# Attention's next rows turned outside TensorE, and MLP norms moved by a step, in a one-core transformer block

**Trace summary.** The page is one execution under the profiler, slowest core; times in us unless marked ns, Lnnn a source line. Parts: engine busy times, 40 slices in busy tenths (PEclk is TensorE's granted clock), DMA queues, the critical chain, the costliest instruction groups (busy, mean ns, idle before and its releaser), DMA issues.

```text
span 1570.4 us, 25642 instructions
## 1 busy us (share of the span) xinstructions
PE 1537.3 (98%) x8104; PEld 1321.5 (84%) x8104; DVE 1079.8 (69%) x3116; ACT 985.6 (63%) x2449; POOL 713.4 (45%) x1069
## 2 busy tenths in 40 slices
PE   7999999999999999999999999999999999999998
PEld 5888888888888888888888888887787787877887
DVE  5666777777777677677777776757657666665765
ACT  6887777767777777777777776744444444444443
POOL 6773455444454555445445544533333333333333
PEclk9999999999999999999999999999999999999999
DMA  4653444444444444444444456573121121111101
GB/s 139 193 165 109 137 152 136 141 154 145 139 147 145 146 142 146 136 155 137 144 143 151 136 164 201 175 256 94 55 67 54 41 67 51 58 54 54 54 28 40
DMA packets 173415, 190.48 MB, mean 121 GB/s; under 512 B 17888, under 2 KB 143840, under 8 KB 173280
## 3 DMA queue, kind: packets, MB, share of 16 engines
q1 hardware_dynamic: 173280, 188.84, 37.6%
HBM read 105.93 MB, written 82.84 MB: 120 GB/s over the span
## 4 chain that ended last, share of the span: by engine, by line
PE 80%; DMA 6%; DVE 5%; ACT 3%; SPq 2%; POOL 1%; issue 1%; DVEq 0%; ACTq 0%
PE fbank L788 14%; PE fbank L790 14%; PE fbank L789 14%; PE obank L788 6%; PE obank L790 6%; PE obank L789 6%; PE ubank L788 4%; PE ubank L790 4%; PE ubank L789 4%; PE ubank L813 3%; PE fbank L891 3%; DMA turned_scratch<-turned 2%; DMA back<-given_scratch 1%; DMA given_scratch<-back 1%; DMA back<-turned_scratch 1%
## 5 line engine op out<-in xcount | busy, mean ns | idle before, releaser
L1366 POOL TENSOR_TENSOR pT_lo<-back,pT_hi 128x512 fp32r<-128x512 f32 x128 | 165.8, 1295 | 285.1 <-ACT pT_hi L742 285.1
L788 PE MATMUL fbank<-xnT_hi,wqk_hi 128*128 128x512 f32 x640 | 250.3, 391 | 1.1 <-DVE xnT_lo L964 1.1
L789 PE MATMUL fbank<-xnT_lo,wqk_hi 128*128 128x512 f32 x640 | 249.8, 390 | 0.0
L790 PE MATMUL fbank<-xnT_hi,wqk_lo 128*128 128x512 f32 x640 | 249.7, 390 | 0.0
L1328 POOL TENSOR_SCALAR probs<-probs,rsum 128x128 f32<-128x128 f32 (+1 forms) x512 | 210.5, 430 | 14.1 <-DVE rsum L987 9.1
L685 ACT ACTIVATE w_raw<-fbank 128x512 f32<-128x512 f32 x128 | 76.3, 596 | 180.4 <-PE fbank L790 180.3
L979 DVE CUSTOM_DVE_ANT_0 probs<-ubank,mask 128x128 f32<-128x128 f32 (+1 forms) x512 | 156.3, 356 | 30.5 <-PE ubank L790 27.0
L1346 POOL TENSOR_TENSOR v_lo<-probs,v_hi 128x512 fp32r<-128x512 f32 x64 | 83.1, 1298 | 180.7 <-ACT v_hi L694 180.7
L655 ACT ACTIVATE zT_hi<-fbank,bias_v 128x512 fp32r<-128x512 f32 x128 | 87.6, 685 | 119.3 <-PE fbank L891 119.3
L1102 DVE SCALAR_TENSOR_TENSOR probs<-w_raw,fbank 128x512 f32<-128x512 f32 x128 | 88.1, 688 | 98.0 <-ACT w_raw L689 83.3
L790 PEld LDWEIGHTS fbank<-xnT_hi,wqk_lo 128*128 128x128 f32 x640 | 120.6, 188 | 25.3
(11 more groups left out here) (166 smaller groups left out, 4501.1 us busy)
## 6 DMA issues: line engine op xcount, KB each, us to landing
turned_scratch<-turned SPq DMA_DIRECT2D x128, 384.0 KB, 2.5
back<-turned_scratch SPq DMA_DIRECT2D x512, 96.0 KB, 2.2
w_raw<-in_w_pairs SPq DMA_DIRECT2D x28, 256.0 KB, 3.1
w_hi_scratch<-w_hi SPq DMA_DIRECT2D x48, 128.0 KB, 2.0
w_lo_scratch<-w SPq DMA_DIRECT2D x48, 128.0 KB, 2.0
x_res<-in_x SPq DMA_DIRECT2D x16, 256.0 KB, 3.0
wqk_hi<-w_hi_scratch SPq DMA_DIRECT2D x16, 256.0 KB, 5.2
wqk_lo<-w_lo_scratch SPq DMA_DIRECT2D x16, 256.0 KB, 5.5
```

Source lines behind the costliest of these rows:

```text
L788: nc.tensor.matmul(out, a[0], b[0], start=start, stop=False, skip_group_check=skip)
L789: nc.tensor.matmul(out, a[0], b[1], start=False, stop=False, skip_group_check=skip)
L790: return nc.tensor.matmul(out, a[1], b[0], start=False, stop=stop, skip_group_check=skip)
L1366: pool.tensor_tensor(lo[:].rearrange("p u b (a j) -> p (u b) a j", j=32), mem.back[m % 2][:, :, 0:2].rearrange("p a u b j -> p (u b) a j") ...
```

**Old kernel.**

| | before |
|---|---|
| time, median of 3 (lowest to highest) | 1574.11 us (1573.72 to 1574.72) |
| the profiled execution's own time; its span | 1572.23 us; 1570.4 us |
| TensorE busy | 1537.3 us (98%) |
| VectorE, ScalarE, GpSimd busy | 1079.8 (69%), 985.6 (63%), 713.4 us (45%) |
| mean share of the DMA engines, main queue | 37.6% |
| granted clock of TensorE, all 40 slices | 9 tenths or more |
| L807, transposes of the next rows, x64 | 283 ns each, 10.1 us busy |
| TensorE's waits at the start, for VectorE's standardised rows and their split | 6.2, 1.1, 1.1 us |
| first standardising on VectorE (L1122), longest of 4 | 1.36 us |
| VectorE block transpose of 128x256 (L1225) | 403 ns |

**Computes.**

```python
x = x + _layernorm(attn(_layernorm(x), W_Q, W_K, W_V, W_O, b_Q, b_K, b_V, b_O))
x = x + _layernorm(ffn(_layernorm(x), gate/up/down, packed 4-bit codes and scales))
# attn: 16 heads of 128, causal softmax(q k^T / sqrt(128)) v, then W_O, summed over the heads
# ffn:  gate = x Wg^T; up = x Wu^T; inter = gelu_tanh(gate) * up; out = inter Wd^T   (2048 wide)
```

**Patch.** The next chunk's rows are turned by four block transposes on VectorE (into the memory of `stream`) after head 8's sums, sent to DRAM and fetched back by SyncE in step 9 (step 13 in the first chunk), and split straight from `x_in` in step 14, ahead of that step's `T` on VectorE. TensorE's transposes and their two PSUM banks are gone. The pieces of the attention output's norm and the residual's load move to other steps. In the MLP the output's statistics are asked for at m = 4 and not m = 3 (13 and not 12 in the first chunk), and the next input's norm is packed into m = 9 to 11. At the start, TensorE multiplies constants 9, 3 and 4 times around the first transposes, and GpSimd begins its weight splits only when all first rows are standardised.

```diff
@@ -70,7 +70,7 @@
 RAW = 2
 FB, UB = 3, 3
 W4_SLOTS = [1, 5, 7, 9, 11, 13, 15]
-X1_ROOTS, NEXT_ROOTS, FIRST_NEXT_ROOTS = 10, 5, 9
+X1_ROOTS, NEXT_ROOTS, FIRST_NEXT_ROOTS = 11, 5, 9
 
 
 class Tally:
...
@@ -112,11 +113,9 @@
         return [("q", 2), ("k", 2), *values[2:], ("T", 1), ("pT", 0), ("scores", 2)]
     plan = [("q", n + 1), ("k", n + 1), ("T", n)]
     if n % HEADS == HEADS - 2:
-        plan += [("xT", 0)]
+        plan.insert(2, ("next", n // HEADS + 1))
     if n > 2:
         plan += [("out", n - 3)]
-    if n % HEADS == HEADS - 2:
-        plan += [("xT", 1)]
     if n > 1:
         plan += [("z", n - 2)]
     plan += [("pT", n - 1), ("scores", n + 1)]
...
@@ -491,7 +493,7 @@
     def next_x(c, i):
 
         if c:
-            sp.wait_ge(s.full, nth(("xT", c, KT - 1)))
+            sp.wait_ge(s.next_lo, KT * c)
         else:
             sp.wait_ge(s.first_xn, TT)
         if c == NCH - 1:
...
@@ -554,6 +556,18 @@
         for a in range(4):
             sp.dma_start(view[32 * a:32 * a + 32].rearrange("p k t h j -> p k (t h j)"),
                          given_v[:, :, a].rearrange("k i c -> i k c")).then_inc(s.given_back, 16)
+
+    def turn_next(c):
+
+        sp.wait_ge(s.next_turned, 2 * c + 2)
+        if c:
+            sp.wait_ge(s.next_back, 64 * c)
+        sp.dma_start(rows_v.rearrange("a i k c -> (a i) k c"),
+                     mem.next_turned.rearrange("p k t r i -> p k (t r i)")).then_inc(s.next_sent, 16)
+        sp.wait_ge(s.next_sent, 16 * (c + 1))
+        for k in range(4):
+            sp.dma_start(mem.rows_back[32 * k:32 * k + 32].rearrange("p a t r i -> p a (t r i)"),
+                         rows_v[:, :, k].rearrange("a i c -> i a c")).then_inc(s.next_back, 16)
 
     for t in range(TT):
         sp.dma_start(mem.x_in[:, t:t + 1], x_v[:, t:t + 1, :]).then_inc(s.first_x[t], 16)
...
@@ -575,6 +589,8 @@
         fetch(n)
         if c and j == 5:
             turn_given(c - 1)
+        elif j == (9 if c else 13):
+            turn_next(c)
         if n == HEADS - 1:
             w4_load(0)
         done = piece_of_step(n - 1) if n else None
...
@@ -586,8 +602,8 @@
         for i in range(2):
             if j == (1 if c else 5):
                 next_x(c, i)
-            elif c and j == 9:
-                load_res(c - 1, i)
+                if c:
+                    load_res(c - 1, i)
             elif c and j == 13:
                 store_x1(c, i)
             elif n == STEPS_ALL - 1:
...
@@ -603,6 +619,8 @@
         sp.wait_ge(s.rows_turned, 2 * n + 2)
         if n:
             sp.wait_ge(s.rows_back, 64 * n)
+        else:
+            sp.wait_ge(s.next_back, 64 * NCH)
         sp.dma_start(rows_v.rearrange("a i k c -> (a i) k c"),
                      mem.rows_turned.rearrange("p k t r i -> p k (t r i)")).then_inc(s.rows_sent, 16)
         sp.wait_ge(s.rows_sent, 16 * (n + 1))
...
@@ -735,8 +753,13 @@
                 full(count, mem.v[0][:, m // 2, :], bank).then_inc(s.hi, 1)
             elif kind == "z":
                 full(count, mem.zT[0][:], bank, mem.bias_v[:, h:h + 1]).then_inc(s.hi, 1)
-            else:
-                full(count, mem.xnT[0][:, m, :], bank).then_inc(s.hi, 1)
+        elif kind == "next":
+            act.wait_ge(s.next_back, 64 * m)
+            act.wait_ge(s.full, nth(("k", n + 1)))
+            for kt in range(KT):
+                act.activation(mem.xnT[0][:, kt, :].rearrange("p (t a i) -> p t a i", a=4, i=BLK),
+                               mem.rows_back[:, :, :, kt, :].rearrange("p a t i -> p t a i"),
+                               ACT.Copy).then_inc(s.next_hi, 1)
         elif kind == "pT":
             act.wait_ge(s.back, 64 * (m + 1))
             act.activation(mem.pT[0][:].rearrange("p u b (a j) -> p (u b) a j", j=32),
...
@@ -826,7 +843,13 @@
                              [p[kt] for p in mem.rows[n // NT % 2]], kt == 0, kt == KT - 1)
             last.then_inc(s.up if up else s.gate, 1)
 
+    def keep_busy(count):
+
+        for _ in range(count):
+            nc.tensor.matmul(mem.ubank[2][:, 0:P], mem.ident[:], mem.mask[:, 0:P], start=True, stop=True)
+
     pe.wait_ge(s.const, 3)
+    keep_busy(9)
     for t in range(TT):
         pe.wait_ge(s.first_xn, t + 1)
         for kt in range(KT):
...
@@ -837,6 +860,8 @@
                 last.then_inc(s.full, 1)
         if t == 1:
             last.then_inc(s.first_xT, 1)
+            keep_busy(3)
+    keep_busy(4)
     pe.wait_ge(s.lo, KT)
     pe.wait_ge(s.w_split, split_count("k", 0))
     for m, kind in enumerate("qk"):
...
@@ -854,12 +879,8 @@
             if kind == "q" and m < HEADS:
                 pe.wait_ge(s.w_split, split_count("k", m))
             if kind == "q" and h == 0:
-                pe.wait_ge(s.lo, split(("xT", m // HEADS, KT - 1)))
+                pe.wait_ge(s.next_lo, KT * (m // HEADS))
             project(bank, h, 0 if kind == "q" else 1)
-        elif kind == "xT":
-            if m == 0:
-                pe.wait_ge(s.xn, c + 1)
-            transpose_x(m, bank).then_inc(s.full, 1)
         elif kind == "v":
             first = j // HG * HG
             if m == 0 and c == 0:
...
@@ -1039,6 +1060,7 @@
             moments()
         elif part in (3, 4):
             dve.wait_ge(s.rstd, x1_norm(c))
+            dve.wait_ge(s.next_sent, 16 * (c + 1))
             given_standard(c - 1, 2 * (part - 3))
         else:
             t = 2 * (part - 5)
...
@@ -1053,11 +1075,18 @@
             stats_of(x_in, 2 * part)
         elif part == 2:
             moments()
+        elif part == 5:
+            turn_next()
         else:
             dve.wait_ge(s.rstd, next_norm(c))
-            last = standardise(x_in, x_in, 2 * (part - 3))
-            if part == 4:
-                last.then_inc(s.xn, 1)
+            after(standardise(x_in, x_in, 2 * (part - 3)))
+
+    def turn_next():
+        for t in range(TT):
+            last = dve.transpose(mem.next_turned[:, :, t].rearrange("p k r i -> p r k i"),
+                                 x_in[:, t, :].rearrange("p (k j r) -> p r k j", r=KT, j=BLK))
+            if t % 2:
+                last.then_inc(s.next_turned, 1)
 
     def spread(n):
 
...
@@ -1076,10 +1105,11 @@
         dve.tensor_tensor(mem.spread[:], mem.spread[:], mem.words[:],
                           ALU.bitwise_or).then_inc(s.spread, 1)
 
-    X1_AT = {(3, "sum"): (-2, -1), (8, "sum"): (0,), (9, "mid"): (1, 2), (10, "sum"): (3,),
-             (12, "sum"): (4,), (13, "mid"): (5, 6)}
-    NEXT_AT = {(2, "sum"): (0,), (4, "sum"): (1, 2), (5, "mid"): (3,), (6, "sum"): (4,)}
-    FIRST_NEXT_AT = {(6, "sum"): (0,), (8, "sum"): (1, 2), (9, "mid"): (3,), (10, "sum"): (4,)}
+    X1_AT = {(3, "sum"): (-2, -1), (9, "mid"): (0, 1), (10, "sum"): (2,), (12, "sum"): (3, 4),
+             (13, "mid"): (5, 6)}
+    NEXT_AT = {(2, "sum"): (0,), (4, "sum"): (1, 2), (5, "mid"): (3,), (6, "sum"): (4,),
+               (8, "sum"): (5,)}
+    FIRST_NEXT_AT = {(6, "sum"): (0,), (8, "sum"): (1, 2), (9, "mid"): (3, 4), (10, "sum"): (5,)}
 
     def extra(c, j, place):
 
...
@@ -1154,8 +1184,14 @@
                 if n < STEPS_ALL - 1:
                     invert_sums(n + 1, (n + 1) % 2)
                     extra(c, j, "sum")
-            else:
-                full(count, mem.xnT[1][:, m, :], mem.xnT[0][:, m, :], bank)
+        elif kind == "next":
+            for kt in range(KT):
+                dve.wait_ge(s.next_hi, KT * (m - 1) + kt + 1)
+                dve.tensor_tensor(mem.xnT[1][:, kt, :].rearrange("p (t a i) -> p t a i", a=4, i=BLK),
+                                  mem.rows_back[:, :, :, kt, :].rearrange("p a t i -> p t a i"),
+                                  mem.xnT[0][:, kt, :].bitcast(F32).rearrange(
+                                      "p (t a i) -> p t a i", a=4, i=BLK),
+                                  ALU.subtract).then_inc(s.next_lo, 1)
         elif kind == "T":
             for b in range(2):
                 dve.wait_ge(s.probs, 2 * m + b + 1)
...
@@ -1231,13 +1267,15 @@
 
 
         if c == 0:
-            finish_at, next_at = {10: (-1,), 12: (0, 1), 13: (2,), 14: (3,), 15: (4, 5)}, 5
+            finish_at = {10: (-1,), 13: (0, 1), 14: (2,), 15: (3, 4), 16: (5,)}
+            next_at = {5: (0,), 6: (1,), 7: (2,), 8: (3,), 9: (4,)}
         else:
-            finish_at, next_at = {2: (-1,), 3: (0,), 4: (1,), 5: (2,), 6: (3,), 7: (4,), 8: (5,)}, 7
+            finish_at = {2: (-1,), 4: (0, 1), 5: (2,), 6: (3,), 7: (4,), 8: (5,)}
+            next_at = {9: (0, 1), 10: (2, 3), 11: (4,)} if c < NCH - 1 else {}
         for part in finish_at.get(m, ()):
             finish_y(part, c)
-        if next_at <= m < next_at + 5 and c < NCH - 1:
-            norm_next_y(m - next_at, c)
+        for part in next_at.get(m, ()):
+            norm_next_y(part, c)
 
     for c, j, kind, m in MLP_STEPS:
         n = c * NT + m
...
@@ -1337,6 +1375,8 @@
 
     for i in range(2):
         half_roots(i + 1, i)
+
+    pool.wait_ge(s.first_xn, TT)
```

(19 more changed lines are left out.)

**Effect.** About level: a run takes 0.31% less time than it did.

| | before | after |
|---|---|---|
| median of 11 runs beside each other (lowest to highest) | 1573.72 us (1572.19 to 1576.0) | 1569.15 us (1564.18 to 1572.72) |
| ratio, 95% interval | 1 | 0.9969 (0.9958 to 0.998) |
| the profiled execution's own time; its span | 1572.23; 1570.4 us | 1569.94; 1568.2 us |

A forecast was written before the change was run, and what follows sets the result against it. TensorE was taken to bound the kernel. Terms 7.7 - 1 + 10.5 + 0.5 + 2 = 19.7 us, of which 18.5 was taken as some freed wait would move to the next limit: 1555.5 us, range 1550 to 1563.

The forecast's parts named there:

- What bounds the kernel: Whole kernel: TensorE, busy 98% of the span, bounds it; only its work or one of its few waits removed moves the end.
- The transposes: Attention: 64 transposes of the next rows leave TensorE, 0.12 us each, 7.7 us gained.
- The new waits: Attention: VectorE's split now ahead of the head's own transpose gives a small new wait in some chunks, about -1 us.
- the attention part: Attention: 7.7 us from transposes leaving TensorE, less about 1 us of new waits behind VectorE's split.
- The slack of the transfers: Attention: VectorE transposes, two transfers' latency and the splits all have about five heads of slack.
- The MLP: MLP: asking one step later meets rows already back; seven waits give 10.5 us, the first chunk about 0.5 us.
- The start: Start: fillers bring faster matmuls earlier, 1.8 us; with GpSimd held back and possible filler delays, together 2 us.
- The way to the other side: Step 14's split and step 9's transfers each hold TensorE over 2 us per chunk, MLP wait moves: about 1579 us; slower 0.03.

**Why the prediction was wrong.**

**What bounds the kernel.** The prediction said that only work taken from TensorE, or one of its waits, moves the end. That holds, but it left out that in attention a loop of other engines runs nearly as long as TensorE's step: TensorE's scores, VectorE's mask, ScalarE's exponentials and next keys, VectorE's low part of these keys, and the next scores. In an ordinary step that low part is ready 0.48 us before TensorE wants it. A mask that came 0.48 us later than before cost nothing at the next scores; one that came 1.1 us later cost 0.47 us.

**The transposes, forecast 7.7 us** for 64 of 0.12 us each. Confirmed at TensorE: the eight steps that held them are 7.4 us shorter in sum.

**The new waits, forecast about 1 us in all. This step failed, and with it the sum** (18.5 us forecast, 4.6 us measured). The prediction saw that the split of the next rows stands ahead of head 14's own turn on VectorE, and priced it as a small wait in some chunks. In the trace the seven steps in which a next chunk begins (the borders) are 4.8 us longer than before in sum, and the three steps behind each 6.9 us: 11.7 us and not 1. The rest of attention is 7.6 us longer on top (5.3 us when the kernel was run again; 1.5 us in the kernel without the turn of the next rows). Without the turn of the next rows, with the MLP part and the start alone, the kernel took 12.2 us less than before; the whole change took 4.6 us less, and 3.7 us less when it was run again. So the attention part, forecast to bring 6.7 us, cost 7.6 to 8.5 us.

The main cause is the order of two pieces of VectorE's work: with the split put behind head 14's turn and nothing else changed, the kernel took 1559.89 us against 1566.99 us for the whole change on the same chip, 7.1 us less. The three steps behind each border show it: 6.9 us longer than before with the split ahead, 0.1 us shorter with it behind. With the split ahead, the turn of head 14's probabilities starts 0.93 us after TensorE's next scores; with it behind, 0.57 us before them; in the kernel before, 1.52 us before them. It is not the late mask that makes these waits: with three quarters of the low split left out the mask was earlier (1.27 us behind the scores, against 1.55 us with the split behind the turn), the turn still 0.32 us late, and 4.6 of the 6.9 us stayed.

The way from the late turn to TensorE is read from the traces; no run changed SyncE's order alone. A late turn is sent late, so SyncE's queue gets late to the transfers of the weights that follow, and head 15's turned probabilities stand behind them: at the six borders after the first the send came 0.6 to 1.5 us after its turn had ended, with the split behind the turn at most 0.3 us. The fetch that follows began 3.7 to 5.2 us after the first scores of the next chunk's first head, against 2.9 to 3.7 us before and with the split behind the turn. ScalarE takes these rows ahead of the next exponentials, so the keys behind them come late and TensorE waits one to three steps after the border. The Trainium skill, "DMA: Bandwidth & Descriptors", section "Anatomy of one DMA — SWDGE (gpsimd) path", says that any semaphore wait happens on the issuing sequencer before dispatch and that the DMA engines themselves do not wait; these transfers are SyncE's, and the trace agrees in that the queue issued them strictly one behind the other.

**What the other order left.** TensorE's transposes had hidden VectorE's work. In step 14 VectorE must turn head 14 (1.03 us) and split the next rows (1.25 to 1.41 us) between the keys and the mask. Before, it did the same, but TensorE spent 0.97 us of that step on transposes, and the mask stood 0.79 us behind the scores; without them it was 1.88 us behind. At six borders TensorE then waited 0.47 us, a wait that vanished (to -0.01 us) when three quarters of the low split were left out, and stayed (0.46 to 0.47 us) when the rows' transfers were left out. With the split behind the turn it is 0.70 us, now for the split itself. Of the 7.4 us taken from TensorE, 5.3 us come back at the seven borders even then. That kernel, 10.8 us under the one before (ratio 0.9919 to 0.9946), is not shown to be faster than the one without any turn of the next rows, 12.2 us under it (0.991 to 0.9935). Other places for the split were not tried. The Trainium skill, "VectorE: DVE Perf Modes", section "Rules for kernel authors", says for a 128x128 transpose: "Use TensorE if PSUM dest is OK". Here the runs agree: TensorE spent 0.97 us per chunk on its eight, VectorE 1.4 us on turning the same rows, with transfers and waits besides.

**The slack of the transfers.** The turned rows were to have about five heads' time for their way through DRAM. True for seven chunks. In the first chunk the rows are sent only in step 13, come back late for step 14, and TensorE waited 1.3 us for them; that border was 2.0 us longer than before, and 0.2 us longer with the transfers left out. Over all, the kernel without these transfers was 3.5 to 4.4 us faster than the whole change.

**The MLP, forecast 11 us** for asking one step later for rows that come back from DRAM. Right, in mechanism and nearly in size. With the MLP part alone the kernel took 1560.77 us against 1571.34 us, 10.6 us less; in the trace of the whole change VectorE's wait for the rows that come back from DRAM is 0.46 us, where it had been 3.98 us, and TensorE's once-per-chunk wait of 1.3 us went with it.

**The start, forecast 2 us**, 1.8 of it for reaching the faster matmuls earlier with constant products in TensorE's first waits. Near: adding it to the MLP part brought 1.65 us. The first projections took 1.8 us less, as forecast (5.6 us in the whole change, 7.35 us before), and the first scores came 2.7 us earlier or more. But with the MLP part and the start alone, 1.45 us went again into one step behind the first heads. That step held no wait over 0.3 us; it began behind a wait of 2.1 us, and TensorE's granted clock was 0.52 in most of its first half. The prediction had no term for that, so the nearness of the sum is in part luck.

**The way to the other side.** The prediction's own worst case was that the split ahead of the turn and the transfers of the next rows in SyncE's queue each hold TensorE over 2 us in every chunk. The first was the mechanism that ruled (7.1 us), the second had a share (3.5 to 4.4 us), each less than was said there. Its last part, that the MLP's wait would merely move, did not come true, and so the kernel was still faster. The case was named and then given little weight: the page showed TensorE at 98%, and no row was read that told how little the other engines had to spare.

**What to carry to other kernels.**

When TensorE is at 98%, read how early the last operand of its next matmul is ready, in an ordinary step, before moving work from it to another engine: here it was 0.48 us, and of 0.97 us taken from TensorE in one step 0.7 us came back in the next. Where a new piece of work has to go onto a loaded engine, try it behind the piece that starts a round trip through DRAM, not ahead of it; that order alone was worth 7.1 us. And ask for data that comes from DRAM one step later rather than stand in an engine's queue for it: with the norm packed to make room for it, that was 10.6 of the 12.2 us of the fastest kernel.

**What the runs showed of the hardware.**

TensorE's granted clock fell to its lower level (1.2 of 2.4 GHz) inside attention, which the kernel before never had. In the kernel after it did so twice; the windows show (stretch, length, busy, granted clock, DMA share, GB/s):

```profile
35.00:38.50 3.50, 3.50 (x14) 0.55 0.80 235
38.50:40.00 1.50, 1.50 (x9) 1.00 0.71 180
966.00:970.00 4.00, 1.92 (x14) 1.00 0.51 158
970.00:972.50 2.50, 2.50 (x11) 0.50 0.46 170
```

The first came with the wait of 2.67 us that ended at 34.95, the second with one of 1.74 us that ended at 969.94. The turn of the next rows is not needed for it: the kernel with the MLP part and the start alone has the first fall too (0.52 from 34.4 to 37.7 us). In the first fall of the kernel after the score matmuls of one sequence took 1.24 us, from 34.95 to 36.19:

```profile
36.19 0.63 PE L830 MATMUL ubank<-k_early,q_early 128*128 128x128 f32 x2
```

At the full clock they took 0.58 us (253.04 to 253.62 in the kernel with the split behind the turn). A wait can so cost more than its length: from the end of the wait to the fourth matmul of the projections that follow it is 3.4 us at 34.95 (34.95 to 38.36), and 1.95 us at the same place in the kernel with the split behind the turn (33.42 to 35.37), 1.5 us less. It is not the length alone that decides. In that kernel a wait of 1.76 us that ended at 33.42 was followed by a granted clock of 1.00 from 34 to 39 us. In the kernel with three quarters of the low split left out a wait of the same 1.76 us ended at 33.88, and the granted clock was 0.50 from 34.4 to 37.7 us.
